# Front of a mixture of experts on eight cores: softmax units ordered by half of the heads, scores between the rotary groups, output projection begun early

**Trace summary.** One profiled execution on the slowest core, in us unless ns is written; L12 is line 12 of the kernel. 1 busy time (PEld: TensorE's weight loads), 2 busy tenths in 40 slices (PEclk: granted clock), 3 DMA queues, 4 the chain that ended last, 5 costly groups with the idle time before them and its releaser, 6 DMA issues. The chain is left out here.

```text
span 696.4 us, 10419 instructions; the slowest of 8 cores (683.5 to 696.4 us)
## 1 busy us (share of the span) xinstructions
PE 561.9 (81%) x3801; PEld 451.0 (65%) x3801; DVE 367.5 (53%) x874; ACT 257.8 (37%) x430; POOL 233.2 (33%) x191
## 2 busy tenths in 40 slices
PE   1888868993968978676899996669999999988647
PEld 0577767782866844344777886455788978976534
DVE  4858646433476044235566442335578866788122
ACT  3476644211423121002356645435732464322211
POOL 0077643331264627740000000021526654445300
PEclk9989989997875989998969989679999999997778
DMA  6847335002685519965320000570062000000032
GB/s 176 291 132 218 131 125 183 1 0 71 203 116 84 162 45 299 287 181 120 128 99 1 1 1 2 193 247 0 15 224 61 1 0 2 1 0 1 0 127 86
DMA packets 33682, 69.90 MB, mean 100 GB/s; under 512 B 3856, under 2 KB 22600, under 8 KB 32480
## 3 DMA queue, kind: packets, MB, share of 16 engines
q1 hardware_dynamic: 32192, 64.72, 31.5%
q10 hardware_dynamic: 1440, 4.51, 1.8%
HBM read 61.64 MB, written 7.59 MB: 99 GB/s over the span
## 5 line engine op out<-in xcount | busy, mean ns | idle before, releaser
L616 PE MATMUL xh_t<-tables,xh_soft 128*125 128x128 f32 x384 | 57.3, 314 | 4.2 <-ACT xh_probsT L854 2.9
L616 PEld LDWEIGHTS xh_t<-tables,xh_soft 128*125 128x125 f32 x384 | 54.1, 222 | 8.5 <-issue 4.8
L847 ACT ACTIVATE xh_soft<-xh_soft,xh_neg_max 128x1500 f32<-128x1500 f32 x32 | 49.1, 1537 | 14.3 <-DVE xh_neg_max L707 14.3
L854 ACT ACTIVATE xh_probsT<-xh_t 125x448 f32<-125x448 f32 x80 | 39.6, 543 | 25.4 <-PE xh_t L616 25.4
L2685 PE MATMUL f1b_u<-f1e_wup,f_tokT 128*128 128x512 f32 (+1 forms) x68 | 36.1, 663 | 13.1 <-DMA f1e_wdown<-f_down 12.2
L1156 PE MATMUL xg_o<-xgp_soft,xg_values 125*128 125x224 f32 x192 | 39.6, 365 | 4.9 <-DVE xg_attended L1318 4.9
L1156 PEld LDWEIGHTS xg_o<-xgp_soft,xg_values 125*128 125x128 f32 x192 | 37.2, 197 | 6.3 <-ACT xgp_soft L1378 5.1
L253 POOL TENSOR_TENSOR f_rstd<-f_var,minus_half 128x1 f32<-128x1 f32 x1 | 0.6, 550 | 116.6 <-DVE f_var L235 116.6
L1429 POOL TENSOR_TENSOR xgp_added<-xgp_soft 125x672 f32<-125x672 f32 x16 | 25.8, 1627 | 39.7 <-ACT xgp_soft L1378 39.6
L1279 DVE SCALAR_TENSOR_TENSOR xgp_soft<-xg_s,xg_rstd,xg_maskT 125x224 f32<-125x224 f32 x96 | 35.5, 443 | 3.0 <-PE xg_s L1132 3.0
L693 DVE CUSTOM_DVE_ANT_0 xh_soft<-xh_s,xh_mask 128x500 f32<-128x500 f32 x48 | 30.1, 676 | 13.1 <-PE xh_s L605 13.1
(11 more groups left out here) (474 smaller groups left out, 1555.4 us busy)
## 6 DMA issues: line engine op xcount, KB each, us to landing
f1e_wup<-f_up SPq DMA_DIRECT2D x16, 512.0 KB, 11.0
f_wq<-L_ffn_Wq SPq DMA_DIRECT2D x1, 4096.0 KB, 16.7
f1a_wo<-L_ffn_Wo SPq DMA_DIRECT2D x4, 1024.0 KB, 13.4
f1e_wdown<-f_down SPq DMA_DIRECT2D x16, 256.0 KB, 12.5
xh_raw<-ctxT SPq DMA_DIRECT2D x4, 750.0 KB, 10.7
kept_rows<-ctx SPq DMA_DIRECT2D x2, 1500.0 KB
ctx_parts<-kept_high SPq DMA_DIRECT2D x4, 750.0 KB, 9.7
ctx_parts<-kept_low SPq DMA_DIRECT2D x4, 750.0 KB, 10.7
```

What stands on the lines that cost most here:

```text
L616: mm = pe.transpose(bank[0:KC, i * 128:(i + 1) * 128], soft[m % KEYS][:, n * KC:(n + 1) * KC], ident)
L847: a.activation(soft[m % KEYS][:, :], soft[m % KEYS][:, :], ACT.Exp, bias=neg_max[:, m:m + 1], accum_out=sums[:, m:m + 1]).then_inc(s["exp_ ...
L854: a.activation(probsT[m % 4][:, 4 * q:4 * q + 4, :, :], by_query(bank), ACT.Copy).then_inc(copied, 1)
```

**Timings so far.**

| what | value |
|---|---|
| median of three runs | 697.51 us |
| profiled execution, its own time | 698.43 us |
| span of its slowest core (core 0) | 696.4 us |
| spans of the eight cores | 683.5 to 696.4 us |
| TensorE busy over the span | 561.9 us (81%) |
| VectorE, ScalarE, GpSimd busy | 367.5, 257.8, 233.2 us |
| the nine rotary groups on VectorE (core 0) | 182.21 to 201.60 us of the span |
| first score matmul to the last of the output projection | 201.66 to 243.64 us |
| VectorE, one score unit | 0.62 us three times (scale and mask, maximum, subtraction) |
| VectorE, one normalisation | 0.61 + 0.20 + 0.63 us |
| ScalarE, one exponential; one rotary swap | 0.58; 1.10 us |

**Computes.**

```python
# L1_ffn of the reference (one of the eight blocks of the layer); x enters layer-normalised
h = _rmsnorm(hidden_states, ln1_w)
pos = jnp.arange(S)
q = (h @ Wq).reshape(B, S, NH, HD)      # NH = 32, HD = 128, S = 56
k = (h @ Wk).reshape(B, S, KVH, HD)     # KVH = 4
v = (h @ Wv).reshape(B, S, KVH, HD)
q = _rope(q, pos)
k = _rope(k, pos)
k = jnp.repeat(k, rep, axis=2)
v = jnp.repeat(v, rep, axis=2)
scores = jnp.einsum('bqhd,bkhd->bhqk', q, k) / jnp.sqrt(jnp.float32(HD))
scores = jnp.where(causal[None, None], scores, jnp.float32(-1000000000.0))
attn = jax.nn.softmax(scores, axis=-1)
o = jnp.einsum('bhqk,bkhd->bqhd', attn, v).reshape(B, S, NH * HD) @ Wo
x = resid + o
resid = x
h = _rmsnorm(x, ln2_w)
# ... router (sigmoid, top 8 of 32), 32 experts and a shared one over h, added to resid
```

**Modification.**

`front_plan` becomes one written list. The scores of a half of the heads (units S0 and S1: heads 0 to 15 of sequence 0 and of sequence 1) come behind R4 and R5, their normalisations behind R6 and R7; S2 and S3 (heads 16 to 31) come behind O1 and A0. The units of the tables `probs` and of T, O and A are renumbered to fit (`part_of`), so that the quarters A0 and A1 of the output projection can stand ahead of S3 and N3. `find_scales` stays tied to R1, R5, R8, T0 and T3, whose places in the list move. The new list is in the diff; no instruction is added or removed.

```diff
--- before.py
+++ after.py
@@ -2097,42 +2097,15 @@
         v.tensor_scalar(self.weights[:, :], self.sel[:, :], self.total[:, 0:1], None, ALU.mult).then_inc(s["routed"], 1)
 
 
-AHEAD = ((1, 1, 0, 1, 0), (1, 1, 0, 0, 0))
-
-
-def front_plan(tiles):
-
-
-
-    def norm(u):
-        return [(op, u, 0) for op in ("P", "P2", "P3", "P4")]
-
-    plan = norm(0) + [("PT", 0, 0), ("V", 0, 0)] + [("R", 0, i) for i in range(2)]
-    for op in norm(1):
-        plan += [op] * (tiles > 1) + [("R", 0, len([key for key in plan if key[0] == "R"]))]
-    plan += [("R", 0, i) for i in range(6, 9)] + [("PT", 1, 0)] * (tiles > 1)
-    for u in range(tiles):
-        ahead = [("V", u + 1, 0)] + [("R", u + 1, i) for i in range(9)] if u + 1 < tiles else []
-        behind = [("A", u - 1, i) for i in range(4)] if u else []
-        late = {n: [(op, u - 1, 0)] for n, op in ((0, "H2"), (1, "H3"), (2, "H1"), (4, "H4"))} if u else {}
-        early = dict(zip(range(5), [[op] for op in norm(u + 2)] + [[("PT", u + 2, 0)]])) if u + 2 < tiles else {}
-        for i in range(4):
-
-            some = AHEAD[u > 0][i]
-            plan += [("S", u, i)] + ahead[:some] + behind[:1] + [("N", u, i - 1)] * (i > 0)
-            ahead, behind = ahead[some:], behind[1:]
-        some = AHEAD[u > 0][4]
-        plan += [("H0", u - 1, 0)] * (u > 0) + ahead[:some] + [("N", u, 3)]
-        ahead = ahead[some:]
-        for n in range(8):
-            some = 2 if len(ahead) > 8 - n else 1
-            plan += [("T", u, n)] + ahead[:some] + [("O", u, n - 1)] * (n > 0)
-            ahead = ahead[some:]
-            plan += late.get(n, []) + early.get(n - 1, [])
-            plan += [("A", u, n - 6)] * (n >= 6 and u == tiles - 1)
-        plan += [("O", u, 7)]
-    u = tiles - 1
-    return plan + [("A", u, i) for i in (2, 3)] + [(op, u, 0) for op in ("H0", "H2", "H3", "H1", "H4")]
+def front_plan():
+
+    steps = "P P2 P3 P4 PT V R0 R1 R2 R3 R4 S0 R5 S1 R6 N0 R7 N1 R8 T0 T1 O0 T2 O1 S2 T3 O2 A0 S3 N2 O3 A1 N3 T4 T5 O4 T6 O5 T7 O6 A2 O7 A3 H0 H2 H3 H1 H4"
+    return [(step[0], 0, int(step[1])) if step[0] in "RSNTOA" else (step, 0, 0) for step in steps.split()]
+
+
+def part_of(n):
+
+    return n // 2 % 2, 2 * (n // 4) + n % 2
 
 
 def transformer_front(nc, core, w, residual, tokT, router, ahead, weights, later):
@@ -2170,7 +2143,7 @@
         probsT = [st.sb(f"probsT{i}", [128, 4 * TOK_TILE]) for i in range(2)]
         outT = st.sb("outT", [128, NH, 2, SLOT])
 
-        plan = front_plan(TILES)
+        plan = front_plan()
         norms = {}
         for op, u, n in plan:
             if op in ("P", "H0"):
@@ -2239,12 +2212,12 @@
                                                start=(k == 0), stop=(k == 1))
                         mm.then_inc(filled, 1)
                     elif op == "S":
-                        b = n // 2
-                        if n == 0:
-                            pe.wait_ge(s["rope"], GROUPS * (u + 1))
+                        b = n % 2
+                        if n % 2 == 0:
+                            pe.wait_ge(s["rope"], (1 + NH // 8, GROUPS)[n // 2])
                         bank, filled = sb.take(pe, ("s", u, n))
                         for j in range(8):
-                            i = 8 * (n % 2) + j
+                            i = 8 * (n // 2) + j
                             mm = pe.matmul(bank[0:TOK_TILE, j * SQ:(j + 1) * SQ],
                                            queriesT[u % 2][:, b, 2 * i:2 * i + 2, :].rearrange("p h q -> p (h q)"),
                                            keysT[u % 2][:, i // 4, b, :], start=True, stop=True)
@@ -2253,9 +2226,10 @@
                         if n % 2 == 0:
                             pe.wait_ge(s["p_ready"], 4 * u + n // 2 + 1)
                         bank, filled = tb.take(pe, ("pT", u, n))
+                        b, g = part_of(n)
                         for j in range(4):
                             mm = pe.transpose(bank[:, j * TOK_TILE:(j + 1) * TOK_TILE],
-                                              probs[n // 4][0:TOK_TILE, 4 * (n % 4) + j, :, :].rearrange("p b q -> p (b q)"),
+                                              probs[b][0:TOK_TILE, 4 * g + j, :, :].rearrange("p b q -> p (b q)"),
                                               ident[0:TOK_TILE, 0:TOK_TILE])
                         mm.then_inc(filled, 1)
                     elif op == "O":
@@ -2263,10 +2237,11 @@
                             sb.copied(pe, ("v", u))
                         tb.copied(pe, ("pT", u, n))
                         bank, filled = tb.take(pe, ("o", u, n))
-                        pe.matmul(bank[:, 0:4 * TOK_TILE], values[u % 2][:, n % 4 * HD:(n % 4 + 1) * HD], probsT[n % 2][:, :], start=True,
+                        g = part_of(n)[1]
+                        pe.matmul(bank[:, 0:4 * TOK_TILE], values[u % 2][:, g * HD:(g + 1) * HD], probsT[n % 2][:, :], start=True,
                                   stop=True).then_inc(filled, 1)
                     elif op == "A":
-                        tb.copied(pe, ("o", u, n + 4))
+                        tb.copied(pe, ("o", u, (2, 3, 6, 7)[n]))
                         if n == 0:
                             pe.wait_ge(s["made"], 5)
                         pe.wait_ge(s[f"wo_in{n}"], 16)
@@ -2346,7 +2321,7 @@
                     v.wait_ge(s["v"], step())
                     v.reciprocal(sums[:, :], sums[:, :]).then_inc(s["v"], 1)
                     v.wait_ge(s["v"], step())
-                    b, at = n // 2, n % 2 * 8
+                    b, at = n % 2, n // 2 * 8
                     if u:
                         for i in (2 * n, 2 * n + 1):
                             tb.filled(v, ("pT", u - 1, i))
@@ -2427,7 +2402,7 @@
                         bank, copied = tb.get(a, ("o", u, n))
                         if n == 0 and u:
                             ab.filled(a, ("att", u - 1))
-                        b, g = n // 4, n % 4
+                        b, g = part_of(n)
                         a.activation(outT[:, 8 * g:8 * g + 8, b, 0:SQ], bank[:, 0:4 * TOK_TILE].rearrange("p (h q) -> p h q", h=8),
                                      ACT.Copy).then_inc(copied, 1)
                     elif op == "H0":
```

**Predicted.** It took VectorE's waits for the scales of chunks 3 and 4 ahead of S2 and S3 as the bound: projection end near 254 to 256 us instead of 243.64, 11 to 12 us lost, hence 709 us, between 701.5 and 715.5.

**Effect.** Change in run time: +2.9%.

| | before | after |
|---|---|---|
| median | 697.51 us (696.41 to 714.6, 5 runs) | 719.0 us (714.85 to 760.45, 5 runs) |
| ratio after/before | | 1.029, 95% interval 1.0249 to 1.0331 |
| profiled execution, its own time | 698.43 us | 718.08 us |
| span of its slowest core | 696.4 us (core 0) | 716.0 us (core 4) |
| TensorE, VectorE busy | 561.9, 367.5 us | 564.2, 364.9 us |

A forecast was written before the change was run, and what follows sets the result against it.

The forecast's parts named there:

- A0 and A1 leave the tail: Front: scores of half the heads, later A0 and A1, fill TensorE's 6.40 us idle time and leave the tail.
- The two waits for later weights hold up S2 and S3: Front, VectorE: chunk 3 before S2, chunk 4 before S3; S2 masked near 230 us, chunk 4 ready near 236.5.
- Chunk 1's scales come 6 us late, since VectorE waits for the scores S0 and for the swap: Front, VectorE: about 2 us for S0, 1.5 us for exponential and swap; R5 and chunk 1 about 6 us later.
- The row of chunk 3 lands late because it stands behind the 2 KB store of scales: Front, DMA: chunk 3's row loads behind a store taking 15.3 us, so it is cast near 226 us.
- If the row lands early enough to hold nothing up, only the overlap counts: 690.5 us: Strongest opposing case: chunk 3's row holds nothing up, only the overlap counts, about 690.5 us; no separate chance given.
- Taken alone, the new order ends the front 7 us earlier: Front: filling TensorE's idle time, taken alone, would end it some 7 us earlier.
- Behind N3 about 10 us are left, for T6, T7, O6, A2, O7 and A3: End of front: these steps follow N3 and take about 10 us, 3.6 us per quarter of the projection.
- The sum: Front: S3, N2, N3 to about 243 us, then about 10 us; projection ends near 254 to 256, not 243.64.
- The lower clock adds 2 us: Front, TensorE: idle in between, it may add 2 us at a lower clock.
- Nothing behind the front absorbs the loss: After the front: nothing absorbs the 11 to 12 us; expert weights already held are used at the same pace.

**Why the prediction was wrong: the waits were seen, their price was not.**

The prediction was 709 us, between 701.5 and 715.5; the time was 719.0 us, 1.029 of the old one. The direction was right and so were the two waits that it rests on, but it forecast a loss of 11.5 us and 21.5 us were measured. The step that failed is that A0 and A1 leave the tail, so that about 10 us are left behind the last normalisation N3: there were 17.1 us.

**The main cause.** The change moved two steps of VectorE that belong to other work, finding the scales of chunks 3 and 4 of later weights, ahead of the masks of the second half of the scores. These scales wait for GpSimd's cast copy of a row that comes by DMA. VectorE stood 12.89 us for chunk 3 and 6.65 us for chunk 4, with all of the softmax, ScalarE's exponentials and TensorE behind it. Two runs show it from both sides: with only these two steps put behind the last normalisation the changed kernel took 706.19 us (1.0106 of before), and with only these two steps moved ahead in the old kernel, its order of units and projection untouched, that kernel took 717.46 us (1.0273). The front, from the first turned keys to the first matmul of the experts, took 63.9 us before, 86.8 us after, 71.8 us in the first of these runs and 83.1 us in the second. The new order costs something of its own, 7.5 us when these steps are out of the way; it overlaps with the waits, and so 19.9 us in the one run and 12.8 us in the other bracket what the waits cost.

Point by point:

- *The two waits for later weights hold up S2 and S3.* Right. The rows landed as the prediction had it in kind: chunk 3 cast at 229.44 us (predicted 226), chunk 4's scales at 239.88 us (predicted 236.5).
- *Chunk 1's scales come 6 us late, since VectorE waits for the scores S0 and for the swap.* Right in kind, short in size: 8.4 us (203.09 against 194.69 us), of which 0.8 us is that core 0 began its front later in this execution (184.24 against 183.40). The two waits were 3.01 and 2.76 us instead of 2 and 1.5. TensorE had stood 4.76 us for the fourth group of queries; then its granted clock was 0.54 from 193.6 to 200.2 us, close to the lower level of 1.2 GHz: the scores of S0 took 2.92 us, where those of S2 and S3 took 1.78 and 1.69 us, and the group R5 took 3.71 us, where the eight query groups of the old kernel took 14.46 us together, 1.8 us each. The two waits had no term for this.
- *The row of chunk 3 lands late because it stands behind the 2 KB store of scales.* Right. With that store issued last, the row of chunk 3 landed in 2.7 us instead of 18.8, the front lost 5.7 us and the time was 715.43 us; the row that then stood behind the store landed in 12.1 us instead of 2.9. The Trainium skill, "DMA: Bandwidth & Descriptors", section "Queues, rings and completion order", says that each DMA engine takes the descriptors of a ring in their order, though a later one may finish its write first; by that rule a load issued behind a slow store is taken up after it, and the traces agree: the store landed at 225.63 us, the row behind it at 229.38. The same page gives 512 B as the least size for the full rate (section "Specifications"); the store's 2.0 KB, which the code lays out one 4-byte element at a time, took 15.3 and 15.5 us here. No run changed that layout, so that the small pieces make it slow is not shown.
- *If the row lands early enough to hold nothing up, only the overlap counts: 690.5 us* (the strongest case against a loss, as the prediction had it). This did not hold. With the row landing in 2.7 us VectorE still waited 8.01 and 6.65 us for GpSimd, which works off one chunk after the other, and the overlap alone had no gain to give, as the next point shows.
- *Taken alone, the new order ends the front 7 us earlier.* This step failed. With the scales of chunks 3 and 4 behind and chunk 1 early, so that neither chunk was in the way of the softmax, the front still took 71.0 us against 63.9 and the kernel took 705.11 us against 697.56. The prediction had counted A0 and A1 as work that leaves the tail. They do not fill idle time only: A0 waits for ScalarE's copy of O2 and takes 5.41 us, and S3's scores, ready to be made, stand behind it in TensorE's list, so VectorE idled 8.57 us. With just S3 and A0 exchanged in this kernel, that wait was 0.75 us and the ratio 0.9961 (0.989 to 1.0032), on another chip.
- *Behind N3 about 10 us are left, for T6, T7, O6, A2, O7 and A3.* This failed too, and it is the largest error in the sum. From the end of N3 (247.09) to the end of the last matmul (264.16) it was 17.1 us. A1 was not done by then: it needs O3's copy, which ScalarE makes behind S3's exponential, so it began at 244.96, took 5.41 us and kept T4 until 250.20 us. That is 3.1 us; T4, T5 and O4, which the prediction left out, take another 2.0 us, and from T6 on it is 11.9 us instead of 10.
- *The sum.* Its own terms give 253 us for the end of the projection (243 and 10), where it says 254 to 256; core 0 ended at 264.16. By then 4.1 us had been lost ahead of N3's end (247.09 instead of 243), and 7.1 us behind it. The 2 us for the clock are not in the 709 us. The prediction also read core 0 alone: there the last matmul of the projection came 19.7 us later in the front, on the median core 23.2 us.
- *The lower clock adds 2 us.* About right as a term: A0 and A1 took 5.53 and 5.41 us where 3.72 us is the length of A2 and A3 in the same trace, together 3.5 us. At most 2.4 us of that lie on the way to the end: VectorE waited 0.71 us for the scores of S3, which stood behind A0, and A1's 1.7 us held up T4. The lower clock at A0 was granted after TensorE had stood 15.80 us. The Trainium skill, "TensorE: Matmul & The Clock Gate", Part 1, says that the slow clock is the default and that activity releases the full one; this trace agrees: a mean granted clock of 0.64 in the 9 us that hold A0, 1.00 in the last 14 us, 251 to 265 us.
- *Nothing behind the front absorbs the loss.* Right. The experts took 61.1 us against 61.5 and the rest 379.4 against 378.5 us (medians of eight cores).

**Where the 22.9 us went.** The front grew by 22.9 us (86.8 against 63.9). Putting the scales of chunks 3 and 4 back takes off 15.0 us, chunk 1 early another 0.8, and the old places of the projection 3.5 more (67.5 us, in a profile from another chip). The last 3.6 us are not explained by a run of their own. With the whole projection late they are all but absent on three of the eight cores (fronts of 63.4, 63.5 and 64.6 us), whose mean granted clock from 217 to 230 us was 1.00, 1.00 and 0.84, and present on the five others (67.4 to 70.5 us), where it was 0.76 or 0.50. The clock goes with them, then; that it causes them, and is not itself the result of longer waits, is argued, not shown. So the scores between the rotary groups gave no gain in any run, at best nothing lost. The idle time of TensorE that they filled, 6.40 us before the change, had not been the limit: VectorE was busy for 18.11 of the 19.60 us of the rotary groups. It has the same rotary, mask and normalisation work in either order, and the interleaving gave it new waits between them (3.01 us for the scores of S0, 2.76 us for the swap behind them).

**What to carry to other kernels.**

When one list orders the steps of all engines, look up everything that is tied to a step before moving it, side work above all: here two small steps for later weights, harmless at the end of VectorE's list, cost 15 us of the front (12.8 us of the time) ahead of the softmax, since what they wait for (a DMA behind a slow store, GpSimd's chunk by chunk) keeps its own time. Long work put early into an in-order queue fills idle time only if what stands behind it isn't what another engine is waiting for; put the short producer (S3's scores, 1.7 us) ahead of the long consumer (A0, 3.7 to 5.5 us). And price a new order from each engine's own list, down to the copy that releases every step, before crediting it with the idle time that it seems to fill.

**What the runs showed of the hardware that was not expected.**

- The store of 2.0 KB of scales slowed more than the row behind it: with it out of the way, the loads of three 256 KB rows landed in a median of 2.8 us against 10.7, and those of the 512 KB expert weights in 4.9 us against 14.2, in the same 50 us of the profile. The row that then stood behind the store took 12.1 us.
- The granted clock can differ between cores that run the same kernel in the same stretch: 1.00 on core 0 and 0.50 on core 3 from 217 to 230 us, in the kernel with all of the projection late, with fronts of 63.5 and 68.6 us.
